# Delta rule: the turned output copied in front of squares and decays, block decays in two buffers, first weights loaded with the tokens

**Profile.** One profiled execution on the slowest core, in us unless ns is written; L12 is line 12 of the kernel. 1 busy time (PEld: TensorE's weight loads), 2 busy tenths in 40 slices (PEclk: granted clock), 3 DMA queues, 4 the chain that ended last, 5 costly groups with the idle time before them and its releaser, 6 DMA issues. The chain is left out here.

```text
span 3548.6 us, 68006 instructions
## 1 busy us (share of the span) xinstructions
PE 2952.2 (83%) x21496; PEld 2341.3 (66%) x21496; DVE 2406.2 (68%) x6209; ACT 1611.8 (45%) x4874; POOL 1444.7 (41%) x1799
## 2 busy tenths in 40 slices
PE   4389999999999999999999999843833799999697
PEld 3277777777777777777777778732511678778543
DVE  3377777777777777777777767540134899999723
ACT  2155555555555555555555555420103344444411
POOL 1554555555555545555554644125071112222200
PEclk9699999999999999999999999956875899999788
DMA  3444444544445445445445444121371100000000
GB/s 130 106 96 91 96 97 92 96 92 98 94 92 100 92 93 101 87 97 102 85 99 95 87 88 83 37 77 27 102 81 15 39 30 15 30 21 24 4 0 24
DMA packets 490107, 258.31 MB, mean 73 GB/s; under 512 B 274090, under 2 KB 476705, under 8 KB 489138
## 3 DMA queue, kind: packets, MB, share of 16 engines
q1 hardware_dynamic: 480786, 234.67, 31.3%
q0 software_dynamic: 6144, 10.52, 2.5%
q10 hardware_dynamic: 2880, 9.44, 0.7%
HBM read 190.02 MB, written 62.39 MB: 71 GB/s over the span
## 5 line engine op out<-in xcount | busy, mean ns | idle before, releaser
L1299 POOL TENSOR_TENSOR rs<-orr,mhalf 128x4 f32<-128x4 f32 x128 | 130.4, 1018 | 623.5 <-DVE orr L1145 623.4
L732 PE MATMUL dx<-wo,ogT 128*128 128x256 f32 x1024 | 259.8, 397 | 120.9 <-ACT ogT L990 120.9
L1071 DVE SCALAR_TENSOR_TENSOR cv<-dx,cwj,cv 128x255 f32<-128x255 f32 (+2 forms) x384 | 183.9, 479 | 256.2 <-ACT cv L892 215.9
L732 PEld LDWEIGHTS dx<-wo,ogT 128*128 128x128 f32 x1024 | 187.3, 193 | 245.3 <-ACT ogT L990 196.3
L1085 DVE SCALAR_TENSOR_TENSOR cv<-dx,cwj,cv 128x255 f32<-128x255 f32 (+2 forms) x768 | 320.0, 471 | 0.2 <-ACT cv L898 0.2
L2093 POOL TENSOR_TENSOR qk<-mc,ms 128x512 f32<-128x512 f32 (+1 forms) x96 | 116.8, 1216 | 484.4 <-DVE ms L2162 484.4
L669 PE MATMUL dx<-wz,xnT 128*128 128x256 f32 x1024 | 276.4, 392 | 0.0
L1343 POOL TENSOR_TENSOR Lb<-Lb,prod 128x30 f32<-128x30 f32 (+14 forms) x480 | 252.8, 527 | 37.6
L657 PE MATMUL dx<-xnT,wqv 128*128 128x256 f32 x1024 | 256.3, 393 | 0.0
L1340 POOL TENSOR_TENSOR prod<-Lb 128x30 f32<-128x30 f32 (+14 forms) x480 | 237.4, 495 | 35.7 <-DMA Lb<-diagonal_blocks 5.3
L1293 POOL TENSOR_TENSOR grow<-grow,cut 128x512 f32<-128x512 f32 x128 | 163.0, 1274 | 194.2 <-DMA grow<-decay_rows 193.7
(11 more groups left out here) (284 smaller groups left out, 7750.5 us busy)
## 6 DMA issues: line engine op xcount, KB each, us to landing
grow<-decay_rows SPq DMA_DIRECT2D x128, 256.0 KB, 5.6
R<-right_inverses SPq DMA_DIRECT2D x128, 256.0 KB, 6.3
T<-left_inverses SPq DMA_DIRECT2D x128, 192.0 KB, 7.1
key_rows<-s2k SPq DMA_DIRECT2D x128, 128.0 KB, 1.7
grow<-decay_rows SPq DMA_DIRECT2D x128, 128.0 KB, 8.7
kq<-key_rows SPq DMA_DIRECT2D x128, 128.0 KB, 6.8
grow<-block_decay_rows SPq DMA_DIRECT2D x128, 64.0 KB, 3.4
diagonal_blocks<-L SPq DMA_DIRECT2D x16, 512.0 KB, 5.8
```

The costliest lines, as they stand in the source:

```text
L732: ins = mm(X3[:, t * S:(t + 1) * S], ogT[:, 2 * t + h, :], wo[head % 2][:, h, :], start=(h == 0), stop=(h == 1))
L1071: stt(out=cv[:, i, n + 1:S], in0=bank[:, 0:S - 1 - n], scalar=cwj[:, 0, TAPS - 2 - n:TAPS - 1 - n], in1=cv[:, i, n + 1:S], op0=ALU.mult, o ...
```

**Old kernel.**

- time, median of 3: 3557.06 us (3547.22 to 3558.19)
- profiled execution: 3550.29 us, span 3548.6 us
- busy over the span: PE 83%, DVE 68%, ACT 45%, POOL 41%
- 400 to 1000 us (steps of the delta rule): PE 564.26 of 600 us, DVE 455.90, ACT 342.31, POOL 319.31, granted clock 1.00
- 100 to 140 us (in the start): PE 13.65 of 40 us, POOL 24.48, granted clock 0.59

**Task.**

```python
x = x + _layernorm(_L0_attn_ref(_layernorm(x), W_qkv, W_z, W_a, W_b, conv_w, A_log, dt_bias, norm_w, W_out))
...
# _L0_attn_ref: HV, HK, DK, DV = 32, 16, 128, 128
qkv = h @ W_qkv.T;  z = h @ W_z.T;  a = h @ W_a.T;  b = h @ W_b.T
conv = sum(xp[:, k:k + Sn, :] * conv_w[:, k] for k in range(4))     # causal, 4 taps
q, k, v = split(silu(conv))                                        # q, k normalised, q scaled
g = -exp(A_log) * softplus(a + dt_bias);  beta = sigmoid(b)
def step(state, inp):                                              # one token, every value head
    state = state * exp(gt)
    delta = (vt - kt @ state) * bt
    state = state + outer(kt, delta)
    return state, qt @ state
o = o * rsqrt(mean(o * o) + EPS) * norm_w * silu(z)
return o.reshape(Bn, Sn, VAL_DIM) @ W_out.T
```

**Change tried.** The copy of the turned output stands in front of the squares and the decays in ScalarE's program. On VectorE the accumulation of the output stands between the first two scalings of the grams. `grow32` and `dec32` have two buffers each, one per half of the sequences, and the loads, exponents and scalings of the start are put in another order. Seven small loads (gate weights, biases, taps, norm weights, the first two key weights) are issued behind the token load, into buffers that stay through the layer.

```diff
@@ make_constants, block.sync
             sp.dma_start(c.x[:, :, :], tokens).then_inc(loaded, 16)
+            for to, of in first_loads:
+                sp.dma_start(to, of).then_inc(d.first_loaded, 16)
             sp.wait_ge(loaded, 16)
@@ delta_gates
-            sp.dma_start(wab[:, :, :], w_ab).then_inc(loaded, 16)
-            sp.dma_start(dtb[:, :], dt_bias[None, :].to_broadcast([P, HV])).then_inc(loaded, 16)
-            sp.dma_start(alog[:, :], a_log[None, :].to_broadcast([P, HV])).then_inc(loaded, 16)
...
-            pe.wait_ge(loaded, 48)
+            pe.wait_ge(d.first_loaded, 16 * FIRST_LOADS)
@@ delta_rule
-        grow32 = m.sb("grow32", [P, 2, B, BLK])
-        dec32 = m.sb("dec32", [P, 2, B, BLK])
+        grow32 = [m.sb(f"grow32_{u}", [P, 2, B, BLK]) for u in range(2)]
+        dec32 = [m.sb(f"dec32_{u}", [P, 2, B, BLK]) for u in range(2)]
...
             def load_block_decays(g, part):
-                wait(sp, s["dec32_done"], 2 * (g + 2) + part)
+                wait(sp, s["dec32_done"], 2 * (g + 2) + part - 1)
@@ block.sync, the start
-            load_k_weights(0)
-            sp.dma_start(cw[:, :, :, :], conv_w).then_inc(s["misc_loaded"], 16)
-            sp.dma_start(nw[:, :], norm_w).then_inc(s["misc_loaded"], 16)
             load_block_decays(-2, 0)
-            load_k_weights(1)
+            load_block_decays(-2, 1)
             sp.dma_start(table[:, :], lut[None, :].to_broadcast([P, LUT])).then_inc(s["index_loaded"], 16)
             for f in range(-16, -12):
                 store_keys(f, f % 2)
-            load_block_decays(-2, 1)
+            load_qv_weights(0)
             for f in range(-12, -9):
                 store_keys(f, f % 2)
-            load_qv_weights(0)
+            load_block_decays(-1, 0)
             for f in range(-9, -6):
                 store_keys(f, f % 2)
-            load_block_decays(-1, 0)
             store_blocks(-1)
@@ block.scalar
             def block_decays(g, part):
                 n = 2 * (g + 2) + part
                 act.wait_ge(s["arg32_done"], 2 * (n + 1))
-                wait(act, s["p1_done"], n)
-                f_(dec32[:, :, :, :], grow32[:, :, :, :], ACT.Exp).then_inc(s["dec32_done"], 1)
+                wait(act, s["p1_done"], n - 1)
+                f_(dec32[part][:, :, :, :], grow32[part][:, :, :, :], ACT.Exp).then_inc(s["dec32_done"], 1)
@@ block.scalar, slot
                 if front:
                     tanh_kq(f, b)
-                if front:
-                    squares(f, u)
-                    decays(f, g, b)
                 if levels:
                     copy_r64(l, (b - 1) % 4)
                 if out:
                     copy_ogT(o)
                 if front:
+                    squares(f, u)
+                    decays(f, g, b)
                     tanh_v(f)
@@ block.vector, slot
                     scale_gram(f, g, b, 0, 0)
-                    scale_gram(f, g, b, 0, 1)
                 if out:
                     accumulate(o, b - 3)
                 if front:
+                    scale_gram(f, g, b, 0, 1)
                     scale_gram(f, g, b, 1, 0)
@@ block.gpsimd, the start
             block_exponents(-2, 0)
+            block_exponents(-2, 1)
             nc.gpsimd.memset(c.w_table[:, :], 0.0).then_inc(s["table_zeroed"], 1)
             block_scales(-2, 1, 0)
-            block_exponents(-2, 1)
             block_scales(-1, 0, 0)
             block_exponents(-1, 0)
             for steps in ELIMINATION[:3]:
                 eliminate(-1, steps)
+            block_exponents(-1, 1)
             block_scales(-1, 1, 1)
-            block_exponents(-1, 1)
             for steps in ELIMINATION[3:]:
                 eliminate(-1, steps)
```

More of the change, by code:

```diff
@@ L71, in _, with make_constants @@
                     pool.sem_clear(handle)
-def make_constants(nc, c, d, tokens):
+def make_constants(nc, c, d, tokens, first_loads):
     with ExitStack() as stack:
@@ L272, in normalise @@
         m.clear()
+FIRST_LOADS = 7
 AHEAD = 2 * B
@@ L280, with delta_gates @@
 INVERTED = 2 * (BLK - 2) + 2
-def delta_gates(nc, c, d, w_ab, a_log, dt_bias, g_dram):
+def delta_gates(nc, c, d, g_dram):
     with ExitStack() as stack:
         m = Memory(nc, stack)
-        wab = m.sb("wab", [P, KT, 2 * HV])
-        dtb = m.sb("dtb", [P, HV])
-        alog = m.sb("alog", [P, HV])
+        wab, dtb, alog = d.wab, d.dtb, d.alog
         ea = m.sb("ea", [P, HV])
@@ L301, in delta_gates @@
         pgT = [m.ps(f"pgT{i}", (HV, 512)) for i in range(4)]
-        loaded, projected, dve, act_done, g_ready, summed, G_ready, turned, gT_ready, stored = (
-            m.sem("gates_" + n) for n in ("loaded", "projected", "dve", "act_done", "g_ready", "summed",
+        projected, dve, act_done, g_ready, summed, G_ready, turned, gT_ready, stored = (
+            m.sem("gates_" + n) for n in ("projected", "dve", "act_done", "g_ready", "summed",
                                           "G_ready", "turned", "gT_ready", "stored"))
@@ L350, in done @@
                 vec.wait_ge(dve, n)
-            vec.wait_ge(loaded, 48)
+            vec.wait_ge(d.first_loaded, 16 * FIRST_LOADS)
             for i in range(2):
@@ L378, in _ @@
         def _(act):
-            act.wait_ge(loaded, 48)
+            act.wait_ge(d.first_loaded, 16 * FIRST_LOADS)
             nc.scalar.activation(ea[:, :], alog[:, :], ACT.Exp).then_inc(act_done, 1)
@@ L387, in delta_gates, with delta_rule @@
         m.clear()
-def delta_rule(nc, c, d, w_k, w_qkv, w_z, conv_w, w_out, norm_w, lut, index, g_dram):
+def delta_rule(nc, c, d, w_k, w_qkv, w_z, w_out, lut, index, g_dram):
     EPS_Q = DELTA_EPS * 4.0 * DK
@@ L394, in delta_rule @@
         m = Memory(nc, stack)
-        wk = [m.sb(f"wk_{u}", [P, KT, P]) for u in range(2)]
+        wk, cw, nw = d.wk, d.cw, d.nw
         wqv = [m.sb(f"wqv_{u}", [P, KT, NF - 1, P]) for u in range(2)]
         wz = [m.sb(f"wz_{u}", [P, KT, 2 * P]) for u in range(2)]
-        cw = m.sb("cw", [P, HK + 2, NF, TAPS])
         cwj = m.sb("cwj", [P, NF, TAPS])
         wo = [m.sb(f"wo_{u}", [P, 2, H]) for u in range(2)]
-        nw = m.sb("nw", [P, 1])
         table = m.sb("table", [P, LUT])
@@ L451, in delta_rule @@
         LV, GD, TLA, TLB = (m.ps(n) for n in ("dLV", "dGD", "dTLA", "dTLB"))
-        names = ("misc_loaded grow_loaded index_loaded g32_loaded "
+        names = ("grow_loaded index_loaded "
                  "l_stored l_loaded rt_stored "
@@ L463, in delta_rule @@
         s = {n: m.sem("d_" + n) for n in names}
-        m.sems.append(d.zero_filled)
+        m.sems += [d.zero_filled, d.first_loaded]
+        g32_loaded = [m.sem(f"d_g32_loaded{u}") for u in range(2)]
         k_stored, k_loaded, rt_loaded, wk_loaded, wqv_loaded, wz_loaded, wo_loaded = (
@@ L487, in load_block_decays @@
                 h0 = 2 * (g + 2)
-                wait(sp, s["dec32_done"], 2 * (g + 2) + part)
+                wait(sp, s["dec32_done"], 2 * (g + 2) + part - 1)
                 for r in range(NBLK):
-                    sp.dma_start(grow32[r * BLK:(r + 1) * BLK, :, :, :].rearrange("p h n c -> p h (n c)"),
+                    sp.dma_start(grow32[part][r * BLK:(r + 1) * BLK, :, :, :].rearrange("p h n c -> p h (n c)"),
                                  d.G[r, None, h0:h0 + 2, part * S:(part + 1) * S]
-                                 .to_broadcast([BLK, 2, S])).then_inc(s["g32_loaded"], 16)
+                                 .to_broadcast([BLK, 2, S])).then_inc(g32_loaded[part], 16)
             def load_decays(f, h0, b):
@@ L632, in project_k @@
                 if b == 0:
-                    pe.wait_ge(wk_loaded[g % 2], 16 * (g // 2 + 2))
+                    wait(pe, wk_loaded[g % 2], 16 * (g // 2 + 1))
                 if within(f, 0, STEPS):
@@ L875, in load_taps @@
                 wait(act, s["convv_done"], 6 * f)
-                act.wait_ge(s["misc_loaded"], 32)
                 f_(cwj[:, :, :], cw[:, g + 2, :, :], ACT.Copy)\
@@ L1201, in block_products @@
                 nc.vector.tensor_tensor(p1[:, :, :, :], blocks[:, :, None, :].to_broadcast([P, B, 2, BLK]),
-                                        dec32[:, :, :, :].rearrange("p h n c -> p n h c"), ALU.mult).then_inc(s["p1_done"], 1)
+                                        dec32[n % 2][:, :, :, :].rearrange("p h n c -> p n h c"), ALU.mult).then_inc(s["p1_done"], 1)
             def accumulate(o, b):
@@ L1309, in block_exponents @@
                 h0 = 2 * (g + 2)
-                pool.wait_ge(s["g32_loaded"], 64 * (n + 1))
+                pool.wait_ge(g32_loaded[part], 64 * (n // 2 + 1))
                 own = c.nG[:, part * B:(part + 1) * B, h0:h0 + 2]
-                tt(grow32[:, :, :, :], grow32[:, :, :, :], own.rearrange("p n h -> p h n")[:, :, :, None].to_broadcast([P, 2, B, BLK]), ALU.add)\
+                tt(grow32[part][:, :, :, :], grow32[part][:, :, :, :], own.rearrange("p n h -> p h n")[:, :, :, None].to_broadcast([P, 2, B, BLK]), ALU.add)\
                     .then_inc(s["arg32_done"], 1)
```

(23 more changed lines are left out.)

**Outcome.** The edit saved 3.3% of the run time.

The changed kernel took 3434.15 us (median of 4 runs, 3428.08 to 3442.33), the kernel before 3553.93 us beside it. The ratio is 0.9666, 95% interval 0.9639 to 0.9693: 3.3% faster. The profiled execution spans 3434.5 us, against 3548.6 us.

The account below looks back on a forecast made before the run. TensorE was taken to set the pace in the steady part, busy 94% of the time. From 3557 us, 113 for the steps and 16 for the start came off, giving 3428 us, range 3400 to 3470.

Parts of the forecast that it names:

- the wait for the copy in each step: TensorE's output projection waits for ScalarE's copy of the turned output, 120.9 us in all; copying first removes the wait.
- 0.94 us a step less a few: Steady delta-rule steps: of the 120.9 us wait, 0.94 us in each of 128 steps, 113 us is gained.
- the accumulation's new place on VectorE: VectorE in each step: swapping the accumulation, together with late decay loads, gives back a few of the 120.9 us.
- hardly a new wait: Steps after the early copy: tanh and scaling come earlier about as much as TensorE does, so little new wait.
- the 8 us that it took off: Steps: the allowance between 120.9 us of wait and 113 us counted, for the accumulation's swap and late decay loads.
- The steps as a sum: All 128 delta-rule steps together: 113 us less.
- The start, 16 us: Start of the kernel: earlier small loads and a second decay buffer together save 16 us, passed on through the inverses.
- The gates: Start: the gates' projection waited 7.37 us for small loads, which now land beneath the token load; about 6 us gained.
- the key projection's start: Start: the first key projection also waited on weights; about 1 us more gained.
- The stall of 9.04 us: Start: TensorE's stall goes, as a second buffer frees the second block of decays from waiting for the first's products.
- The wait in front of the last block decays: Start: the 17.40 us wait stays nearly whole, as GpSimd's elimination stands ahead of those exponents in both orders.
- The way to the slower side: Late turned output delays squares, decays, tanh: about 1 us lost in each of 128 steps, about 3670 us; slower 0.03.

**Why the prediction was nearly right in time and not in its parts.**

The main cause of the 3.3% is that TensorE's output projection no longer waits for ScalarE's copy of the turned output. That wait fell from 120.9 to 0.8 us, and the regular step (the median distance from one step's gram matmul to the next one's) from 16.65 to 15.31 us. With the copy alone put back behind squares and decays, the kernel took 3510.03 us, only 28.7 us less than the kernel before on the same chip, and the wait was 117.1 us again.

- **That the wait for the copy in each step sets the pace, and that an early copy removes it.** Right. The copy now stands at 1011.62, in the time in which ScalarE idled, and the squares start without a wait at 1012.33.
- **That this is worth 0.94 us a step less a few.** The size was off: the regular step lost 1.34 us. Two things are in it. The early copy alone, with everything else as before, gave 0.77 us (step 15.88), since a wait for VectorE's accumulation came up behind it. And the wait in TensorE's row is not its whole price. From the start of the gram matmuls to that of the projection it was 2.07 us (1005.64 to 1007.71) and is 0.96 (1013.09 to 1014.05), 1.11 less where the row showed 0.94; the medians over the steps from 400 to 1900 us are the same 2.07 and 0.96. The likely reason is the projection's first weight load: at 1013.62 it now lies under the gram matmuls, which run for 1.13 us, whereas before it started with the projection at 1007.71, when the copy was there. No run tests this by itself. The page "TensorE: Matmul & The Clock Gate" of the Trainium skill, section "Step-by-step: what each phase is for", says that weight loads are pulled ahead of matmuls in flight; the trace agrees, as this load starts 0.60 us before the modelled end of the gram matmuls. The idle time of the weight loads at this line fell from 245.3 to 81.2 us.
- **That the accumulation's new place on VectorE would give a little back.** Wrong in sign. It is worth 0.57 us a step with the copy early, by a run that put it back (15.88 us), and 0.13 with the copy late (16.52). Either order alone gives 0.77 or 0.13 us, both 1.34. Over the whole stretch from the first gram to the last it is less uneven, as longer steps in each head took much back: 72.1 us with the early copy alone, 16.3 with the late copy, 93.1 with both.
- **That hardly a new wait would come.** This step failed. The prediction named late decay loads, but as a part of the 8 us that it took off. The third step of each head takes 19.86 us where it took 16.64, 4.55 over the regular one, because a decay load lands late and the decays wait 2.4 to 5.8 us. TensorE was idle for 2.64 us of such a step on average, and the other 1.9 us are work that took longer, most of it at a lower granted clock (0.91 over the step, where a regular one has 1.00), which the prediction did not have at all. The load is issued behind the inverses, block decays, keys and diagonal blocks of the new head. It was so before too: the way from the first store of the inverses to the mask took 25.1 us on average and takes 24.9, and ScalarE's decays waited over 0.2 us in nine heads of fifteen. The slack was already used up. Now the two steps in front of it are some 1.3 us shorter each, and GpSimd's inversion ends 2.2 us later against them. With four of the loads ahead of it, 256 KB, issued two steps earlier, the step fell to 17.45 us and the grams' stretch by 34 us, a part of which may be the other chip's.
- **The steps as a sum.** Forecast 113 us less, measured 93.1. It can be put together, roughly, as 127 x 1.34 = 170, less 15 x 4.55 = 68 for the long steps, less 14 x 0.69 = 10 for the last fourteen, without a key projection, which fell by 0.65 us and not by 1.34 (14.67 to 14.02). That is 92. So the shorter regular step was worth 49 us more than the 121 us of the wait, and 78 us were taken back where the forecast had 8: misses of opposite sign that left the sum 20 us short. That the time came out only 6 us from the forecast of 3428 is luck beyond this: 5.1 us came behind the last gram, where nothing was changed, the medians lie 119.8 us apart where the two profiled executions lie 114.1 apart, and the kernel before took 3553.93 us beside the changed one and not 3557.
- **The start, 16 us.** Right as a sum, 15.9 measured, and 15.6 in the run without the early copy; not in all of its parts. The gates gave 4.63 us where 6 were forecast, and the key projection's start 1.3 more, where about 1 was. The stall of 9.04 us did not go entirely: 2.53 us are left, and the stall behind it grew from 7.74 to 8.77. The wait in front of the last block decays, forecast as nearly whole, shrank by 2.7 us (17.40 to 14.71), which made up for that. No run separates the early loads from the second buffers and the new order of the start.
- **The way to the slower side**, in which the copy holds up squares and decays, did not come: the squares start without a wait.

**What to carry to other kernels.**

When a wait that recurs in each step of the bounding engine is removed, look at the next instruction that uses the same buffer: in a regular step the gain of the first reordering (0.77 us) nearly doubled with the second (1.34 us), which alone was worth 0.13. Then look for what comes once in several steps and was only just in time before; a load behind which one step of a head was 0.55 us long cost 4.55 us a head when the steps shrank, 1.9 of them outside TensorE's idle time and mostly where its granted clock had fallen behind the wait. Where a load can be issued earlier without another buffer, try it ahead of the stretch where the queue is full.

**What the runs showed of the hardware.**

- The wait in front of a matmul cost more here than TensorE's own row shows: the row showed 0.94 us, and with the wait gone the distance from the start of the instruction ahead shrank by 1.11 us. That the hidden weight load makes the difference is likely and not tested.
- The lateness of a load is not that of its own size. A decay load's two issues took 0.36 and 0.47 us in most steps, but in the crowded one the first issue alone took 4.08 us, and the mask that needs it started 14.1 us after that issue began (1175.85 to 1189.96). In the kernel before it was so too, with an issue of 3.68 us and 12.6 us to the mask (1108.31 to 1120.86). The page "DMA: Bandwidth & Descriptors" of the Trainium skill, section "Queues, rings and completion order", says that each DMA engine consumes the descriptors of a ring in order. The run with four loads moved out from ahead of it fits this without proving the order: the decays' wait in the same head fell from 4.29 to 2.59 us.
- A wait of TensorE can cost more than its idle time, as the granted clock can fall behind it: in the long step shown it was 0.50 (1.2 GHz) from 1196 to 1199 us, after 3.07 us of idle time in one piece. Two long steps of the changed kernel with 3.13 us of idle time each took 18.87 us where the granted clock stayed at 1.00 (554.94 to 573.81) and 20.41 us where it was 0.92 (681.35 to 701.76).
